# Quantised feed-forward of a transformer stack: integers of x two rounds ahead, odd rounds through memory, four context buffers and another order in the last stage

### What is the reference?

```python
def _L0_ffn_ref(x, w_gate, w_up, w_down):      # x: the layer norm of x
    x = act_qdq(x)
    up = act_qdq(x @ lpbq_dequant(w_up).T)
    gate = act_qdq(x @ lpbq_dequant(w_gate).T)
    sig = fixed_qdq_u16(jax.nn.sigmoid(gate))
    gate = act_qdq(gate * sig)
    o = act_qdq(gate * up)
    return o @ lpbq_dequant(w_down).T           # inner width 768
...
x = x + jnp.tanh(g_ffn[0]) * _L0_ffn_ref(_layernorm(x, axis=-1), ...)
```

### What does the change do?

In the gate stage the integers of x are made two rounds ahead instead of one, and their split follows the maxima of the second unit of a round; TensorE turns the next round's x after the first unit. Odd rounds instead of even ones go through memory in all four stages. In the last stage there are four context buffers instead of two, and two integer buffers instead of three; VectorE makes the three low halves of a round first, and the means, the statistics and the residual come behind them in another order.

```diff
 def streamed(c):
-    return c % 2 == 0
+    return c % 2 == 1
+def stream_unit(at):
+    return at // HQ4 * 2 * HQ4 + HQ4 + at % HQ4
...
 # gate stage, tensor
-                        if u == 1 and c + 1 < NT:
+                        if u == 0 and c + 1 < NT:
                             turn(c + 1)
...
 # gate stage, scalar
-                    ahead = c + 1 < NT
-                    if ahead:
-                        quantise(c + 1, range(0, 2))
                     keep(c * HQ4)
-                    if ahead:
-                        quantise(c + 1, range(2, CT))
+                    if c + 1 < NT:
+                        columns(c + 1)
                     keep(c * HQ4 + 1)
-                    if ahead:
-                        columns(c + 1, 0)
-                        columns(c + 1, 1)
+                    if c + 2 < NT:
+                        quantise(c + 2)
                     keep(c * HQ4 + 2)
...
 # gate stage, vector
                 split(0)
+                split(1)
...
-                        if u == 1 and c + 1 < NT:
-                            split(c + 1)
+                        if u == 2 and c + 2 < NT:
+                            split(c + 2)
...
 # last stage
-    BANKS, RING, DEEP = 4, 5, 3
+    BANKS, RING, DEEP, CRING = 4, 5, 2, 4
...
-        ctx = [ph.sb(f"ctx{i}", [P, SC * D]) for i in range(2)]
+        ctx = [ph.sb(f"ctx{i}", [P, SC * D]) for i in range(CRING)]
...
-                        if s + 2 < k.NB:
-                            sp.dma_start(ctx[s % 2][:, :], k.ctxN[s + 2]).then_inc(ctx_loaded[s % 2], 16)
+                        if s + CRING < k.NB:
+                            sp.dma_start(ctx[s % CRING][:, :], k.ctxN[s + CRING]).then_inc(ctx_loaded[s % CRING], 16)
...
 # last stage, vector
                     if c < NT:
                         low(c * HQ4)
+                        low(c * HQ4 + 1)
+                        low(c * HQ4 + 2)
                         value_means(c * SEQ)
-                        low(c * HQ4 + 1)
+                    if 0 <= c - 2:
+                        statistics(c - 2)
+                    if c < NT:
                         value_mean_unit(c * SEQ)
                         value_means(c * SEQ + 1)
-                        low(c * HQ4 + 2)
-                        value_mean_unit(c * SEQ + 1)
-                    if 0 <= c - 2:
-                        statistics(c - 2)
                     if 0 <= c - 1 < NT:
                         residual(c - 1)
+                    if c < NT:
+                        value_mean_unit(c * SEQ + 1)
```

More of the change, by code:

```diff
@@ L977, in _, with columns @@
             def _(act):
[L978 to L982, removed]
+                def columns(n):
+                    act.wait_ge(x_stored[n % 4], 16 * (n // 4 + 1))
+                    for i in range(2):
+                        act.wait_ge(turned, 2 * n + i + 1)
+                        nc.scalar.activation(half(xT[n], i), ps_x[i][:, :], ACT.Copy).then_inc(xT_ready, 1)
                 def keep(t):
@@ L988, in keep, with quantise @@
                         act.wait_ge(g_stored[at % RING], 16 * (at // RING))
-                        before = (at - RING) // HQ4 * 2 * HQ4 + (at - RING) % HQ4
-                        act.wait_ge(g_max, 2 * (before + 1))
+                        act.wait_ge(g_max, 2 * (stream_unit(at - RING) + 1))
                     nc.scalar.activation(unit_home(k, ring, t), ps_g[t % BANKS][:, :], ACT.Copy).then_inc(g_copied, 1)
-                def quantise(n, js):
+                def quantise(n):
                     wait(act, turned, 2 * n)
-                    for j in js:
+                    for j in range(CT):
                         at = n * CT + j
@@ L1001, in _ @@
                 act.wait_ge(unit_ready, 3)
-                quantise(0, range(CT))
-                columns(0, 0)
-                columns(0, 1)
+                quantise(0)
+                columns(0)
+                quantise(1)
                 for c in range(NT):
-                    ahead = c + 1 < NT
-                    if ahead:
-                        quantise(c + 1, range(0, 2))
                     keep(c * HQ4)
-                    if ahead:
-                        quantise(c + 1, range(2, CT))
+                    if c + 1 < NT:
+                        columns(c + 1)
                     keep(c * HQ4 + 1)
-                    if ahead:
-                        columns(c + 1, 0)
-                        columns(c + 1, 1)
+                    if c + 2 < NT:
+                        quantise(c + 2)
                     keep(c * HQ4 + 2)
@@ L1200, in load @@
                     if at >= RING:
-                        before = (at - RING) // HQ4 * 2 * HQ4 + (at - RING) % HQ4
-                        sp.wait_ge(o_max, before + 1)
+                        sp.wait_ge(o_max, stream_unit(at - RING) + 1)
                     sp.dma_start(ring[at % RING][:, :], k.unitD[at]).then_inc(p_loaded[at % RING], 16)
@@ L1298, in phase_q4_down @@
         o_loaded = [ph.sem(f"o_loaded{i}") for i in range(RING)]
-        ctx = [ph.sb(f"ctx{i}", [P, SC * D]) for i in range(2)]
+        ctx = [ph.sb(f"ctx{i}", [P, SC * D]) for i in range(CRING)]
         vp = [ph.sb(f"vp{i}", [P, VALS]) for i in range(2)]
-        ctx_loaded, v_stored = ([ph.sem(f"{n}{i}") for i in range(2)] for n in ("ctx_loaded", "v_stored"))
+        ctx_loaded, v_stored = ([ph.sem(f"{n}{i}") for i in range(count)] for n, count in (("ctx_loaded", CRING), ("v_stored", 2)))
         ones_ready, mean_step, centred = (ph.sem(n) for n in ("ones_ready", "mean_step", "centred"))
@@ L1315, in load @@
                     if at >= RING:
-                        before = (at - RING) // HQ4 * 2 * HQ4 + (at - RING) % HQ4
-                        sp.wait_ge(down_done, before // HQ4 + 1)
+                        sp.wait_ge(down_done, stream_unit(at - RING) // HQ4 + 1)
                     sp.dma_start(ring[at % RING][:, :], k.unitD[at]).then_inc(o_loaded[at % RING], 16)
@@ L1326, in _ @@
                 load_x(1)
-                for s in range(2):
+                for s in range(CRING):
                     sp.dma_start(ctx[s][:, :], k.ctxN[s]).then_inc(ctx_loaded[s], 16)
@@ L1353, in _ @@
                     for c in range(SC):
-                        pool.tensor_tensor(heads(vp[s % 2], c)[:, :, 0:DH1], ctx_heads(ctx[s % 2], c), mean_heads(vmean[s % 2], c),
+                        pool.tensor_tensor(heads(vp[s % 2], c)[:, :, 0:DH1], ctx_heads(ctx[s % CRING], c), mean_heads(vmean[s % 2], c),
                                            ALU.subtract).then_inc(centred, 1)
@@ L1397, in value_means @@
                 def value_means(s):
-                    dve.wait_ge(ctx_loaded[s % 2], 16 * (s // 2 + 1))
+                    dve.wait_ge(ctx_loaded[s % CRING], 16 * (s // CRING + 1))
                     wait(dve, centred, 2 * (s - 1))
-                    v.tensor_reduce(vmean[s % 2][:, :], ctx[s % 2][:, :].rearrange("p (n d) -> p n d", d=DH1), AX.X,
+                    v.tensor_reduce(vmean[s % 2][:, :], ctx[s % CRING][:, :].rearrange("p (n d) -> p n d", d=DH1), AX.X,
                                     ALU.add).then_inc(mean_step, 1)
```

### Where does the old version spend its time?

The page is one execution under the profiler, slowest core; times in us unless marked ns, Lnnn a source line. Parts: engine busy times, 40 slices in busy tenths (PEclk is TensorE's granted clock), DMA queues, the critical chain, the costliest instruction groups (busy, mean ns, idle before and its releaser), DMA issues. The chain is left out here.

```text
span 1884.0 us, 27530 instructions; the slowest of 8 cores (1866.4 to 1884.0 us)
## 1 busy us (share of the span) xinstructions
PE 1440.0 (76%) x9802; PEld 967.6 (51%) x9802; DVE 1329.3 (71%) x2450; ACT 934.7 (50%) x1488; POOL 384.5 (20%) x430
## 2 busy tenths in 40 slices
PE   0499999478889969947777847999385589856698
PEld 0388887234334324416666526887132367724555
DVE  7499999477669989864556845888495585675653
ACT  0466666366557878754553443443263433355221
POOL 3344443000000000001222104778100300101100
PEclk9999999699999989978888878999697788987899
DMA  7221221222235545665663846775320000000000
GB/s 228 76 69 58 68 72 42 97 115 112 90 123 179 180 156 179 183 212 198 202 202 112 268 156 187 197 197 151 126 89 1 23 13 13 1 1 23 1 1 23
DMA packets 106952, 208.34 MB, mean 111 GB/s; under 512 B 14016, under 2 KB 51904, under 8 KB 105792
## 3 DMA queue, kind: packets, MB, share of 16 engines
q1 hardware_dynamic: 106816, 206.58, 34.7%
HBM read 133.07 MB, written 73.40 MB: 110 GB/s over the span
## 5 line engine op out<-in xcount | busy, mean ns | idle before, releaser
L1436 PE MATMUL q4d_ps_d<-wdT_high,q4d_o 128*128 128x256 f16 x384 | 81.4, 316 | 63.3 <-DVE q4d_o L1383 63.3
L896 PE MATMUL q4c_ps_u<-X,wuT_high 128*128 128x512 f16 x384 | 115.2, 382 | 15.3 <-PEq L72 15.3
L896 PE MATMUL q4a_ps_g<-X,wgT_high 128*128 128x512 f16 x384 | 121.3, 399 | 1.2 <-ACT X L982 1.2
L896 PE MATMUL q4b_ps_u<-X,wuT_high 128*128 128x512 f16 x384 | 115.8, 384 | 8.0 <-PEq L72 4.3
L1436 PEld LDWEIGHTS q4d_ps_d<-wdT_high,q4d_o 128*128 128x128 f16 x384 | 43.5, 113 | 75.8 <-DVE q4d_o L1383 65.7
L2231 DVE TENSOR_REDUCE hmax<-q8a_ps_h 128x2 f32<-128x1024 f32 x64 | 75.2, 1219 | 5.7 <-PE q8a_ps_h L2145 5.5
L1400 DVE TENSOR_REDUCE q4d_vmean<-q4d_ctx 128x8 f32<-128x512 f32 x32 | 21.9, 686 | 80.6 <-DMA q4d_ctx<-in_ctxN 80.4
L896 PE MATMUL q4a_ps_g<-X,wgT_low 128*128 128x512 f16 x192 | 77.1, 401 | 0.0
L1887 ACT ACTIVATE mlstm_E<-mlstm_ps_a 128x512 f32<-128x512 f32 x96 | 57.2, 596 | 36.8 <-PE mlstm_ps_a L1825 22.5
L896 PE MATMUL q4b_ps_u<-X,wuT_low 128*128 128x512 f16 x192 | 73.3, 382 | 0.0
L896 PE MATMUL q4c_ps_u<-X,wuT_low 128*128 128x512 f16 x192 | 73.3, 382 | 0.0
(11 more groups left out here) (595 smaller groups left out, 4503.1 us busy)
## 6 DMA issues: line engine op xcount, KB each, us to landing
units<-q4a_gate SPq DMA_DIRECT2D x24, 512.0 KB, 2.7
q4b_gate<-units SPq DMA_DIRECT2D x24, 512.0 KB, 4.7
units<-q4b_gate SPq DMA_DIRECT2D x24, 512.0 KB, 5.4
q4c_prod<-units SPq DMA_DIRECT2D x24, 512.0 KB, 4.5
units<-q4c_prod SPq DMA_DIRECT2D x24, 512.0 KB, 5.4
q4d_o<-units SPq DMA_DIRECT2D x24, 512.0 KB, 5.2
values<-q4d_vp SPq DMA_DIRECT2D x32, 260.0 KB, 3.7
mlstm_va<-values SPq DMA_DIRECT2D x32, 260.0 KB, 3.7
```

The lines of the kernel that those rows point to most:

```text
L896: mm = nc.tensor.matmul(out[:, b * TB:(b + 1) * TB], weights[:, h * H0 + j * P:h * H0 + (j + 1) * P], xp[:, (part * DH + h) * TB:(part * D ...
L1436: mm = nc.tensor.matmul(ps_d[c % BANKS][:, j * D:(j + 1) * D], part_of(c * HQ4 + h // 2, o)[:, h % 2 * TB + j * P:h % 2 * TB + (j + 1) * P ...
```

### How fast was the old version?

| what | value |
|---|---|
| time, median of 3 runs | 1886.89 us (1886.81 to 1907.95) |
| profiled execution | 1885.73 us |
| its span, slowest of 8 cores | 1884.0 us (1866.4 to 1884.0) |
| PE busy | 1440.0 us (76%) |
| VectorE busy | 1329.3 us (71%) |
| ScalarE busy | 934.7 us (50%) |
| 350 to 536 us (gate stage): PE, VectorE, ScalarE busy | 151.17, 123.97, 110.52 us; granted clock 0.93; DMA 114 GB/s |
| 832 to 1018 us (last stage): PE, VectorE, ScalarE busy | 136.79, 92.77, 98.27 us; granted clock 0.84; DMA 201 GB/s |

### What was expected?

The prediction took a waiting TensorE to bound the gate and last stages: 1887 - 27 (gate stage) - 40 (last stage) = 1820 us, range 1803 to 1846 us.

### Faster or slower?

Change in run time: -3.1%.

The changed kernel is faster: against the kernel before, the ratio of times is 0.9693, with a 95% interval of 0.964 to 0.9747. Its profiled execution, the shortest of its six runs, took 1822.24 us, where that of before took 1885.73 us; by the ratio the gain is less, 0.9693 x 1886.89 = about 1829 us. The plain medians of the six runs each (1843.48 and 1898.56 us) hold disturbed runs, in which some cores' clock fell; the ratio leaves them out.

What follows compares the result with a forecast made beforehand.

Steps and rivals of the forecast that it cites:

- 27 us from the gate stage: Gate stage: integers and split a round earlier remove TensorE's wait; 29 us over 15 rounds, taken as 27 us.
- 40 us from the last one: Last stage: a pair of rounds falls from about 23.3 to 17.6 us, 8 x 5.7 = 45 us, taken as 40.
- The step that was mis-sized there: Gate stage: TensorE's 1.97 us wait in each 10.80 us round goes, leaving 8.8 us; 29 us over 15 rounds.
- The waits for context tiles: Last stage: VectorE waits 80 us for context tiles; four context buffers and low halves first take this away.
- TensorE's idle time of 63 us in the last stage: Last stage: low halves queued behind VectorE's context waits keep TensorE idle 63 us; the change takes this away.
- The step that failed in the last stage: Last stage: rounds waiting for a streamed load take 9.7 us, the others 7.9 us, 17.6 us a pair.
- that handing over for the streamed units: Last stage: with two integer buffers ScalarE and VectorE need about 6 us more for a round's last units after landing.
- The waits for loads: Last stage: streamed units load only after an earlier round is multiplied, landing 3.8 us after issue; such rounds take 9.7 us.
- The odd rounds: All stages: odd rounds through memory move first-load waits from stage starts to the last store at their ends; nothing in sum.
- The outcome "not faster": Last stage: two integer buffers and delayed streamed units keep a pair at 23 us; about 1858 us; within 2% 0.12.

### Why was the prediction right in its time and wrong in several of its terms?

The forecast was 1820 us, 27 us from the gate stage and 40 us from the last one. The time of the profiled run was 1822.24 us, 63 us less than before; it was the shortest run of six, and by the ratio of 0.9693 the time is about 1829 us. That the total came out so close is luck: two errors nearly cancelled. The gate stage gave 39 us and the last one 28 us (25 us by the median of the cores), and the stage of the product with the sigmoid lost 4 us.

- **The main cause of the gain is the gate stage.** With the integers of x and their split made a round earlier, TensorE no longer waits 1.97 us before each turn. The stage fell from 190.5 to 151.2 us; with this stage alone put back it took 190.8 us again, and with the turn alone put back to its old place 152.2 us. So it is the earlier integers, not the place of the turn.
- **The step that was mis-sized there** is the gain of a round, 1.97 us of wait out of 10.80 us, times 15 rounds. One steady round was taken for all. Five of fourteen rounds took 12.49 us, since after the wait the granted clock fell for a part of them (0.66 on average in a stretch of 4.1 us and 0.50 in 3.2 us of it, against 1.00 after the turn of a short round), and with the wait those 8.4 us went too. The Trainium skill, "TensorE: Matmul & The Clock Gate" (The HAM clock gate), says that the clock is 1.2 GHz or 2.4 GHz and follows how busy TensorE has lately been; the windows agree, and the changed stage, without waits, stayed at 1.00 (375 to 500 us).
- **The waits for context tiles** (80 us of VectorE in the last stage) did go, as forecast: 3 us are left. But it was said that four context buffers and the new order, low halves first, do it together. Either is enough: with the new order and two buffers the stage took 175.8 us as in the full change; with four buffers and the old order 169.5 us; with neither, and with the three integer buffers of before, 197.8 us.
- **TensorE's idle time of 63 us in the last stage**, which the forecast laid to those waits and took away with them, mostly stayed: 47.8 us were left. 28.1 of the 63.3 us were one wait before the stage's first matmul (now 19.7 us), and between rounds 35.2 us became 28.1 us. What the forecast left out is the clock: TensorE's busy time for the same matmuls fell from 144.6 to 130.7 us. Before, streamed rounds behind waits of about 5 us ran at a mean clock near 0.78 and took about 10 us, not the 7.9 us that the sum gave to TensorE; what that cost the stage by itself, no run prices.
- **The step that failed in the last stage** is the claim that after this only rounds waiting for a streamed load are slow (9.7 us) and the others take TensorE's 7.9 us. Rounds three to fourteen take 10.20 us each, and none of them waits for a load. With two integer buffers VectorE and ScalarE work by turns, and VectorE's means, statistics and residual (3.8 us a round) stand in series with two waits of 2.2 us for ScalarE. The prediction had counted that handing over for the streamed units, but not VectorE's other work in the same line for every round. That this is the limit is shown by a third integer buffer: it took the stage from 175.8 to 160.9 us. And in the run with the gate stage put back, every other round took TensorE 9.70 instead of 8.03 us at a lower clock, and the rounds still came every 10.20 us.
- **The waits for loads** that the prediction put into the sum are real, but they lay hidden under this ring: they came out, 35.8 us of them, when the third integer buffer was there, with 18.24 to 19.25 us a pair of steady rounds, where the forecast had 17.6 us.
- **The odd rounds** were counted as nothing. In the product with the sigmoid they cost 4.2 us (150.7 to 154.9 us): its last round is now a streamed one, and 4.3 us pass from VectorE's last instruction to the next stage, where 0.9 us passed before; the other 0.8 us was not traced. In the last stage they are worth 2.7 us at most. Together that is close to nothing.
- The outcome "not faster", with a pair of rounds of the last stage staying at 23 us behind two integer buffers, named the right part: two buffers did cost, as the third one showed (14.9 us of the stage), but not the whole gain. Its 1858 us takes 29 us for the gate stage, where the sum took 27 us; with 27 us it is 1860 us.

### What carries over to other kernels?

A wait of 2 us on TensorE can cost more than 2 us: look through all rounds of a stage, not one, and at the granted clock behind the wait, before the wait is priced. Where several fixes for one wait are made together, price them one by one: here either more buffers or a later place in VectorE's order was enough, and the memory for two context buffers would have been better spent on the third integer buffer (14.9 us). When work of an in-order engine is moved behind its urgent part, check what used to fill its waits: here 1.0 us a round (10.20 against 9.18 us) went from inside the waits to behind them, against about 9 us won once, at the start (20.2 us before the first matmul against 11.4 us, medians of the cores).

### What did the runs show of the hardware?

In the gate stage with a wait of 1.97 us in each round, between 8.8 us of matmuls, the granted clock fell in every third round, in the same pattern in two kernels (rounds of 12.49, 10.80 and 10.80 us); in the changed kernel, without the waits, it stayed at 1.00 from 375 to 500 us. Context tiles of 256 KB took 4.3 to 6.2 us from issue to landing by the median of each kernel, and up to 10.9 us in the changed kernel. With three integer buffers a core moved 250 GB/s over 139 us of the last stage, with all eight cores running the same program.
